# A graph network's third layer: the look-up of edge scores and the aggregation pass in one stage

**Trace summary.** How to read it: one execution, slowest core, us unless ns; L and a number is a source line. 1 busy time by engine, 2 the same in 40 slices (tenths; PEclk the granted TensorE clock), 3 DMA queues, 4 the chain that set the end, 5 groups by cost and what they waited for, 6 DMA issues and landing times.

```text
span 2351.5 us, 61688 instructions
## 1 busy us (share of the span) xinstructions
PE 1642.0 (70%) x26502; PEld 1488.4 (63%) x26502; DVE 1637.9 (70%) x2443; ACT 586.8 (25%) x1123; POOL 734.6 (31%) x735
## 2 busy tenths in 40 slices
PE   6526999815746666667676623599677769995799
PEld 5426999714635555556565523598677669995688
DVE  8759999786487878778888867332699954445322
ACT  0102333220014334334334424310000033442000
POOL 0472000005777777777777750000000000000000
PEclk9956999956867878788877755699755579998899
DMA  3016777405359888899899997897477689991676
GB/s 64 12 30 243 290 288 291 191 0 147 85 164 298 314 297 271 296 297 330 277 315 309 300 280 256 345 328 285 188 274 276 240 298 318 319 316 44 257 265 235
DMA packets 162060, 566.07 MB, mean 241 GB/s; under 512 B 42574, under 2 KB 60566, under 8 KB 153440
## 3 DMA queue, kind: packets, MB, share of 16 engines
q1 hardware_dynamic: 81032, 323.06, 37.5%
q10 hardware_dynamic: 54888, 165.17, 21.0%
q0 software_dynamic: 25968, 75.38, 10.7%
HBM read 392.06 MB, written 171.46 MB: 240 GB/s over the span
## 4 chain that ended last, share of the span: by engine, by line
DVE 36%; PE 32%; DMA 12%; issue 10%; POOL 6%; ACT 2%; DVEq 1%; ACTq 0%; POOLq 0%; SPq 0%
PE bank L992 7%; PE bank L1040 6%; PE bank L1179 6%; DMA LH<-hots 5%; DVE srcE L1706 4%; DVE HW L1427 4%; DVE STR L1702 4%; PE bank L982 4%; DMA strips<-rT 3%; DVE STR L1695 3%; PE bank L914 2%; DVE LH L1441 2%; DVE STR L1937 2%; POOL LH L559 2%; DVE rT L1945 2%
## 5 line engine op out<-in xcount | busy, mean ns | idle before, releaser
L559 POOL DMA_INDIRECT LH<-p_tab,idxA x320 | 320.3, 1001 | 447.7 <-DMA p_tab<-STR 350.5
L1097 PE MATMUL wide<-TB,STR 112*128 112x256 f16 x2688 | 361.3, 301 | 45.4 <-DVE STR L1756 38.9
L1097 PEld LDWEIGHTS wide<-TB,STR 112*128 112x128 f16 x2688 | 284.8, 108 | 105.5 <-DVE STR L1756 30.6
L992 PE MATMUL bank<-TB,STR 128*128 128x128 f32 x2600 | 338.6, 282 | 0.0
L992 PEld LDWEIGHTS bank<-TB,STR 128*128 128x128 f32 x2600 | 306.1, 192 | 0.0
L1427 DVE TENSOR_TENSOR HW<-LH,W 128x1600 f16<-128x1600 f16 x208 | 204.9, 986 | 131.7 <-DMA LH<-hots 97.4
L676 ACT COPY STR<-bank 128x400 f32<-128x400 f32 x416 | 185.0, 497 | 314.0 <-PE bank L982 314.0
L982 PE MATMUL bank<-HW,LH 128*128 128x50 f16 x6656 | 212.8, 187 | 46.8 <-DVE HW L1427 26.5
L982 PEld LDWEIGHTS bank<-HW,LH 128*128 128x128 f16 x6656 | 199.8, 98 | 65.1 <-DVE HW L1427 34.7
L1067 PE MATMUL bank<-HW,LH 128*128 128x50 f16 x2240 | 85.3, 199 | 171.7 <-DVE HW L1728 102.6
L1067 PEld LDWEIGHTS bank<-HW,LH 128*128 128x128 f16 x2240 | 78.8, 106 | 181.9 <-DVE HW L1728 97.4
(11 more groups left out here) (261 smaller groups left out, 2352.3 us busy)
## 6 DMA issues: line engine op xcount, KB each, us to landing
hots<-LH SPq DMA_DIRECT2D x104, 712.0 KB, 3.1
LH<-hots SPq DMA_DIRECT2D x104, 712.0 KB, 5.2
STR<-lo_dram SPq DMA_DIRECT2D x104, 512.0 KB, 4.2
LH<-hots ACTq DMA_DIRECT2D x70, 712.0 KB
strips<-rT ACTq DMA_DIRECT2D x104, 400.0 KB
STR<-strips SPq DMA_DIRECT2D x13, 3200.0 KB, 12.7
STR<-strips SPq DMA_DIRECT2D x26, 1600.0 KB, 6.8
loP<-hots ACTq DMA_DIRECT2D x34, 712.0 KB
```

What stands on the lines that cost most here:

```text
L559: pool.indirect_dma_start(out=PG[j % 4][:, t, :], out_offset=None, in_=p_tab, in_offset=bass.IndirectOffsetOnAxis(ap=idxA[:, c, t:t + 1], ...
L992: return pe.matmul(bank[4 + par][:, q * F:(q + 1) * F], STR[:, par, q, h, :], TB[:, h, :], start=(h == 0), stop=(h == B - 1))
L1097: m = pe.matmul(wide[i % 2][:, j * NA * HID:(j + 1) * NA * HID], OH[i // 2][:, t, i % 2 * 2 + j, :], PT[:, t, w, :], start=(t == 0 and w = ...
```

**Timings so far.**

- median of 3 runs: 2360.44 us (2348.68 to 2364.66)
- profiled execution: 2353.29 us, span 2351.5 us, mean granted clock 0.805
- PE busy: 1642.0 us (70%)
- DVE busy: 1637.9 us (70%)
- ACT busy, POOL busy: 586.8 us (25%), 734.6 us (31%)
- DMA: 566.07 MB, mean 241 GB/s
- L1199 PE, look-up matmuls: x4992, 151.2 us
- L1427 DVE, weighing, all passes: x208, 204.9 us, mean 986 ns
- L982 PE, building chunks, both passes: x6656, 212.8 us
- L992 PE, products, both passes: x2600, 338.6 us

**Reference program.**

```python
def _L2_gnn_ref(x, edge_index, edge_type, rel_emb, W_lin, W_attn):
    x_trans = x @ W_lin.T
    src_idx, tgt_idx = (edge_index[0], edge_index[1])
    sum_feat = x[src_idx] + rel_emb[edge_type]
    attn = jax.nn.sigmoid(sum_feat @ W_attn.T)
    msg = x_trans[src_idx] * attn
    out = jax.ops.segment_sum(msg, tgt_idx, num_segments=x.shape[0])
    return jax.nn.relu(out)
...
    h = jnp.maximum(_layernorm(x, axis=-1), 0.0)
    x = x + _L2_gnn_ref(h, edge_index, edge_type_200, L2_gnn_rel_emb, L2_gnn_W_lin, L2_gnn_W_attn)
```

**Patch.** Look-up c of a chunk, and the weighing, building and product of the chunk ten before it (`LAG`), go in one loop on each engine. The sigmoid is taken per pair of blocks. The compared tiles are written in place over the broadcasts, four of them (`BC`), which move with the one-hots of the high part and the products to tiles that are idle by then (`srcE`, `typE`, `maskE`, `Hn`); look-ups write banks 6 and 7. The first three broadcasts and four reloads no longer wait for the look-ups.

```diff
+LAG = 10
@@ SP
+                def broadcast(j):
+                    if j >= 4:
+                        sp.wait_ge(look_done, j - 3)
+                    sp.dma_start(BC[j % 4], lod[j:j + 1, :].broadcast_to([P, CW * P])).then_inc(bc_got[j % 4], 16)
+                def reload(i):
+                    if i >= 4:
+                        sp.wait_ge(chunk_built, NCH + i - 3)
+                    sp.dma_start(LH[i % 4][:], hots[i]).then_inc(hots_got[i % 4], 16)
...
-                for i in range(NCH):
-                    if i == 0:
-                        sp.wait_ge(look_used, NCH)
-                    elif i >= 4:
-                        sp.wait_ge(chunk_built, NCH + i - 3)
-                    sp.dma_start(LH[i % 4][:], hots[i]).then_inc(hots_got[i % 4], 16)
+                for j in range(3):
+                    broadcast(j)
+                for i in range(4):
+                    reload(i)
+                sp.wait_ge(pass_in, 3)
+                broadcast(3)
+                for j in range(4, NCH + 9):
+                    if j < NCH:
+                        broadcast(j)
+                    if j - 9 >= 4:
+                        reload(j - 9)
@@ ACT
+                def attention(k):
+                    act.wait_ge(sig_ask, k + (PB + 1))
+                    at = bass.ds(k * P, P)
+                    act.activation(rT[:, at], rT[:, at], ACT.Sigmoid).then_inc(sig_done, 1)
-                def chunks(k, par, first):
+                def chunks(k, par, first, more=True):
                     for c in range(CPB):
+                        if g == 2 and c == 6 and more:
+                            attention(k + 1)
...
-                column(rT[:], rT[:], ACT.Sigmoid)
@@ PE
+                def look_up(c, u, first=False):
+                    pe.wait_ge(bc_hot, c + 1)
+                    if not first:
+                        pe.wait_ge(look_used, c - 1)
+                    for i in range(CW):
+                        for w in range(3):
+                            m = pe.matmul(bank[6 + u % 2][:, i * B:(i + 1) * B], BC[u % 4][:, i * P:(i + 1) * P], stab[:, w, :],
+                                          start=(w == 0), stop=(w == 2))
+                    m.then_inc(look_done, 1)
+                def build(k, c, par, sums):
+                    build_chunk(k, c, c0, False)
+                    if sums:
+                        product(k - 1, 1 - par, False, range(B2 * c // CPB, B2 * (c + 1) // CPB))
+                def both(k, par, looks=True, builds=(True, True), sums=(True, True)):
+                    for c in range(CPB):
+                        if looks:
+                            look_up(k * CPB + c, c)
+                        late = c < LAG - CPB
+                        if builds[0 if late else 1]:
+                            if late:
+                                build(k - 2, c + (2 * CPB - LAG), par, sums[0])
+                            else:
+                                build(k - 1, c - (LAG - CPB), 1 - par, sums[1])
@@ DVE
+                for j in range(2, NCH + LAG):
+                    if j < NCH:
+                        low(j)
+                    if j < NCH + 2:
+                        sum_up(j - 2)
+                    if j < NCH:
+                        high(j)
+                    if j < NCH + 1:
+                        pick(j - 1)
+                    k, c = (j - LAG) // CPB, (j - LAG) % CPB
+                    at = slice(k * P, (k + 1) * P)
+                    if c == CPB - 1 and k + 1 < PB:
+                        new = slice((k + 1) * P, (k + 2) * P)
+                        v.wait_ge(dve_step, n[0])
+                        tt(rT[:, new], rT[:, new], RV[:, new], ALU.add)
+                        v.nop().then_inc(sig_ask, 1)
+                    if c == 0 and k >= 0:
+                        v.wait_ge(sig_done, PB + k + 1)
+                        link(v.scalar_tensor_tensor(out=rT[:, at], in0=rT[:, at], scalar=WS, in1=mT[:, at],
+                                                    op0=ALU.mult, op1=ALU.mult))
+                        split2(at, rT[:, at])
+                    if j >= LAG:
+                        weigh_again(j - LAG)
```

More of the change, by code:

```diff
@@ L81, in build @@
         QB = aggf[:, 0:B * HID].rearrange("p (b f) -> p b f", f=HID)
-        BC = [stream[:, i * 1024:(i + 1) * 1024].bitcast(BF16) for i in range(4)]
         srcE = sb("srcE", [P, BE, SLOT], I32)
@@ L88, in build @@
         wE = srcE[:].bitcast(F32)
+        idle = [t[:].rearrange("p b s -> p (b s)").bitcast(F32) for t in (srcE, typE, maskE)]
+        BC = [t[:, 0:CW * P // 2].bitcast(BF16) for t in idle + [Hn[:].rearrange("p b f -> p (b f)")]]
         RV = ewE[:].rearrange("p b s -> p (b s)")
@@ L108, in build @@
         HB = B + B % 2
-        HMf = [t[:].rearrange("p c x -> p (c x)") for t in HM]
         HWf = [t[:].rearrange("p c w x -> p (c w x)") for t in HW]
         typB = LH[0][:, 0:BE * SLOT].bitcast(BF16).rearrange("p (b s) -> p b s", s=SLOT)
-        HV = [t[:, 0:CW * HB].rearrange("p (c x) -> p c x", x=HB) for t in HMf]
+        HV = [idle[2][:, 1024 + i * CW * HB // 2:1024 + (i + 1) * CW * HB // 2].bitcast(F16).rearrange("p (c x) -> p c x", x=HB)
+              for i in range(2)]
         HH = [HWf[i // 2][:, (i % 2) * CW * B2:(i % 2 + 1) * CW * B2].rearrange("p (c x) -> p c x", x=B2)
@@ L115, in build @@
         LW = [t[:, 0:CW * SLOT].rearrange("p (c e) -> p c e", c=CW) for t in LH]
-        VP = stream[:, 4608:4608 + B * CW].rearrange("p (i h) -> p i h", h=B)
-        VPS = [VP, stream[:, 4096:4096 + B * CW].rearrange("p (i h) -> p i h", h=B)]
+        VPS = [t[:, 1024:1024 + B * CW].rearrange("p (i h) -> p i h", h=B) for t in idle[0:2]]
         xf = X[:].rearrange("p b f -> p (b f)")
@@ L451, in rows @@
                     sp.dma_start(S1[k % 2], strips1[k].rearrange("p c n -> p (c n)")).then_inc(a_got[k % 2], 16)
-                sp.wait_ge(s_ready, 1)
                 lod = lo_dram.rearrange("k (c d) e -> (k c) (d e)", d=CW)
[L456 to L464, removed]
+                def broadcast(j):
[6 more added lines that the diff above has]
+                    sp.dma_start(LH[i % 4][:], hots[i]).then_inc(hots_got[i % 4], 16)
                 for u in range(2):
                     sp.wait_ge(n_put[u], 16 * NCH // 2)
-                for i in range(NCH):
-                    if i == 0:
-                        sp.wait_ge(look_used, NCH)
-                    elif i >= 4:
-                        sp.wait_ge(chunk_built, NCH + i - 3)
-                    sp.dma_start(LH[i % 4][:], hots[i]).then_inc(hots_got[i % 4], 16)
+                for j in range(3):
[9 more added lines that the diff above has]
+                        reload(j - 9)
                 sp.wait_ge(pass_in, 4)
@@ L827, in agg @@
                     act.copy(AGG[:, bass.ds(k * 2, 2), :], bank[4 + par][:, 0:2 * F].rearrange("p (q f) -> p q f", q=2)).then_inc(agg_saved, 1)
+                if g == 2:
+                    attention(0)
                 chunks(0, 0, True)
@@ L833, in one_pass @@
                 agg(1, 1)
-                with act.Fori(1, (PB - 1) // 2) as m:
+                with act.Fori(1, (PB - 1) // 2 - 1) as m:
                     chunks(m * 2 + 1, 1, False)
@@ L838, in one_pass @@
                     agg(m * 2 + 1, 1)
+                chunks(PB - 2, 1, False)
+                agg(PB - 3, 0)
+                chunks(PB - 1, 0, False, False)
+                agg(PB - 2, 1)
                 agg(PB - 1, 0)
@@ L987, in one_pass @@
                 c0, k0 = CHUNKS_BEFORE[g], g * PB
-                pe.wait_ge(pass_in, g + 1)
+                if g == 0:
+                    pe.wait_ge(pass_in, 1)
                 def step(par, q, h):
@@ L1012, in pair @@
                             product(k - 1, 1 - par, first_sums, range(B2 * c // CPB, B2 * (c + 1) // CPB))
+                def look_up(c, u, first=False):
[21 more added lines that the diff above has]
+                                build(k - 1, c - (LAG - CPB), 1 - par, sums[1])
+                if g == 2:
+                    for c in range(CPB):
+                        look_up(c, c, c < 2)
+                    pe.wait_ge(pass_in, 3)
+                    both(1, 1, True, (False, True), (False, False))
+                    both(2, 0, True, (True, True), (False, True))
+                    with pe.Fori(1, (PB - 1) // 2) as m:
+                        both(m * 2 + 1, 1)
+                        both(m * 2 + 2, 0)
+                    both(PB, 1, False)
+                    both(PB + 1, 0, False, (True, False))
+                    product(PB - 1, 0, False)
+                    return
                 pair(0, 0, g == 0, False, False)
@@ L1191, in rows @@
                 pe.wait_ge(s_ready, 1)
[L1193 to L1207, removed]
                 one_pass(2)
@@ L1445, in first_pass @@
                 v.wait_ge(agg_saved, PB)
[L1447 to L1455, removed]
             def hop(g):
@@ L1916, in rows, with low, high, pick @@
```

(41 more changed lines are left out.)

**After the run.** The edit saved 1.4% of the run time.

The median is 2325.64 us (2315.17 to 2336.39, four runs) against 2360.41 us: a ratio of 0.9862, with a 95% interval from 0.9812 to 0.9911, so 34.8 us or 1.4% faster.

What follows compares the result with a forecast made beforehand. The prediction took DMA to bound the joint stage at 3.6 us a chunk: 94 x 3.6 + 55 = 393 us, about 400 with stalls, against 459.7, saving 60 us; it predicted 2302 us, range 2262 to 2345.

Steps and rivals of the forecast that it cites:

- a joint stage of 400 us: Joint stage: 94 x 3.6 + 55 = 393 us, about 400 with stalls, against 459.7 before; 60 us saved.
- overlapping two stages that have different limits pays: Look-ups (DVE-limited, 1.90 us a chunk) and pass (TensorE-limited, 2.29 us) ran one after the other; 94 chunks of each overlap.
- So the limit moves to DMA: Joint chunk: DMA needs 2.2 us of reload plus 1.45 of broadcast, 3.6 us, against TensorE 3.0 and DVE 3.05.
- 1.45 at 0.50 and so about 0.72 at full clock: Joint chunk on TensorE: 48 look-up matmuls, 1.45 us at clock 0.50, about 0.72 at full; with 2.29 makes 3.0 us.
- TensorE held at the low clock: Joint stage: TensorE, waiting on data, held at 0.50; 6.0 us a chunk, time 2520 us; given little; slower by over 1%: 0.07.
- not 19: Start of the joint stage: about 10 look-ups left alone, 19 us.
- as forecast (36): End of the joint stage: ten chunks without look-ups (23 us) and the last product (13 us).
- allowed 7 for stalls: Joint stage: 393 us summed, taken as about 400 with stalls on landing.

**Why the forecast was right in its direction and too large.**

The forecast was 2302 us (2262 to 2345), 58 us less than before, by a joint stage of 400 us in place of 459.7. Measured were 2325.64 us, 34.8 us less, and a joint stage of 438.0 us. That is inside the range, but not for the reason given.

**Right: overlapping two stages that have different limits pays.** Before, a chunk cost 1.90 us in the look-ups, where DVE was full, and 2.29 us in the pass, where TensorE was full: 4.19 us. Joint, it costs 3.96 us on the mean of 94 chunks. That is 22 us over 94 chunks; the 12.5 us between the stages (1881.10 to 1893.62: the column's sigmoids and splits) go too, and a slower start takes some 10 back. This is read from the two traces; no run undid the overlap alone.

**Wrong: "So the limit moves to DMA", at 3.6 us a chunk.** The limit is TensorE: its matmuls take 3.45 us per joint chunk (3.67 in every fourth, 3.5 in the mean), and about 0.5 us more is lost to loading its code and to the low clock after some of these stops, which makes 3.96 us in the mean. This loss is the main cause of the gain being smaller than forecast, since 3.5 us alone is less than the 3.6 forecast. When 100 of the 104 broadcasts were left out, DMA fell from 0.87 to 0.60 busy, and an undisturbed chunk still took 3.45 us; when the look-ups were cut from 48 to 32 matmuls per chunk with all bytes kept, it took 3.05 us. DMA is close behind: 0.87 busy of 3.96 us is about 3.4 us a chunk. The size of the forecast is in part luck. With the stops inside the loop's turns gone (few broadcasts, or one wide matmul for three) a chunk took 3.59 to 3.64 us and the kernel had a ratio of 0.9763 to 0.9782 to the kernel before (2298 to 2303 us), near the forecast's own 3.6 us and ratio of 0.975; but it was TensorE's 3.5 us and the stops at the jumps that made it so, not DMA's 3.6.

**Mis-sized: the look-up's 48 matmuls, "1.45 at 0.50 and so about 0.72 at full clock".** They took 1.20 us at the granted clock of 1.00, or 25 ns per matmul of 25 columns, against 1.28 us (27 ns) at 0.50, from the start of the first look-up (1679.66) to that of the second (1680.94). The forecast's 1.45 is the length of a row, whose end overlaps what follows. Matmuls of 50 columns gained more, from 42 to 26 ns (32 in 1.33 us from 1708.36 to 1709.69, at 0.50, and in 0.83 at 1.00). I halved a group of the smallest matmuls as if all of its time were columns. The Trainium skill, in "TensorE: Matmul & The Clock Gate" (section "Wait — 56ns, not 53.3ns?"), says that the start of one matmul never follows that of the last by less than about 25 ns, however few its columns; the trace agrees, with 25 ns here. One of 176 columns took 76 ns (16 in 1.22 us). Each of these matmuls also loads its own weights (PE and PEld have equal counts), and no run separates the two. With the measured look-up, 2.29 + 1.20 makes 3.5 us, not 3.0.

**Left out of the sum: code.** TensorE's loop of two pairs has grown by 768 look-up matmuls (16 chunks x 48). In pass 2 before, the instruction queue brought 10 packets in 180 us; in the joint stage it brings 65 in 330 us, of 16 KB each (1.06 MB), some 12 in each turn of about 64 us, so the loop is loaded again in every turn. That this queue brings TensorE's code is seen in the kernel before: with TensorE's loop of pass 2 alone written out, its packets rose from 10 to 27. TensorE then stood idle 29.3 us, at times in the middle of 48 matmuls that have nothing to wait for. Two parts could be taken away singly. With the loop written out, the 2.4 to 3.2 us at each jump back were gone and the time was 2306.74 us (ratio 0.9800 to the kernel before, against 0.9862 with the loop; the joint chunks in the profile 349.7 us against 372.6). With most broadcasts left out (2298.41 us, ratio 0.9763), or with fewer instructions at the same TensorE time (one matmul of 176 columns for three of 25: 2302.58 us, ratio 0.9782), the idle times inside the turns were gone and those at the jumps stayed. The Trainium skill, in "Runtime: NRT & Kernel Launch" (section "Instruction fetch mechanics"), says that code is refilled in blocks of 16 KiB by a DMA queue of the engine's own, that a taken branch out of the loaded blocks stalls, and that the refill in sequence is mostly hidden. The packets' size and the stalls at the jumps agree; the last holds for pass 2 of the kernel before, where the loop written out cost nothing (ratio 1.0015), and not for the joint stage, where 16.6 us in 320 stayed.

**The forecast's strongest way to be slower, TensorE held at the low clock, came about in small.** The stage was granted 0.94 to 0.97, but after a stop of 1.5 us one chunk's building and products ran at a granted 0.59, 1.4 us longer than at 1.00; not every such stop was followed by it. The idle 29.3 us are about 0.35 us per chunk over 330 us, and the stretches at the low clock are estimated to make up most of the rest of the 0.5 us.

**The rest.** The first look-ups took 28.7 us, not 19, since DVE now makes the tables `Hn` and `TB` (5.3 us) between the second look-up and the third, and then makes the first block's weights in steps that follow one another; the end took 36.7 us, as forecast (36). So of the 38 us that the stage was longer than forecast, about 34 lie in the joint chunks and 10 at the start, and the forecast had allowed 7 for stalls.

**What to carry to other kernels.**

When two stages are joined, add up each engine's time per step at the clock and matmul size that it will have: here a group of matmuls of 25 columns measured at the low clock did not halve at the high one. Count the instructions of the joined loop as well: where its code no longer stays loaded, each turn paid 2.4 to 3.2 us at the jump here, and with the DMA engines 0.87 busy, mostly with data, the code came late inside the turn too. Writing the loop out, with the same work, was worth about 15 us here (ratios to the kernel before of 0.9862 and 0.9800, whose intervals overlap slightly).

**What the runs showed of the hardware that I had not expected.**

- A matmul of 25 columns cost 25 ns at the full clock and 27 at half of it: 48 in 1.20 and 1.28 us.
- Loading code suffers from loading data: about as many packets (65 in 330 us, 69 in 320 us) brought idle times inside the loop's turns at a DMA share of 0.87 and none at 0.60.
- At a DMA share of 0.92, code at one packet in 6.7 us cost nothing. With the joint loop written out, 62 packets in 320 us (one in 5.2 us) came with 16.6 us of idle time, at a mean share of 0.91.
- A stop of 1.5 us in an otherwise full TensorE was followed by a granted clock of 0.59 over the next 3.8 us, which made a chunk 1.4 us longer; after a stop of 1.60 us elsewhere the clock stayed at 1.00.
